# Four last stores on SP's queue, a load and an exp reordered in a network stage, and logits ahead of the first turns of a masked attention

### What does this kernel compute?

```python
h = relu(layernorm(x)); x = x + L0(h, adj)   # 16 heads: seq = h @ W_seq, softmax over neighbours, W_out, elu
h = relu(layernorm(x)); x = x + L1(h, adj)   # twice: A = top-p softmax attention, Xf = R @ Xf, Xa = A @ Xa
                                             # Z += Xf @ U1 + Xa @ U2; then a layernorm of h + Z
h = relu(layernorm(x)); x = x + L2(h, adj)   # 8 heads, then the network:
    # h = elu(att @ Wh)
    # out = relu(enc @ W1.T + b1); out = relu(out @ W2.T + b2); out = relu(out @ W3.T + b3); out = out @ W4.T + b4
h = relu(layernorm(x)); x = x + L3(h, adj)   # masked attention:
    # q, k, v = h @ W.T + b;  z = scale * (q @ k.T) * adj;  z = where(z == 0, -10000, z)
    # out = relu(softmax(z, axis=1) @ v)
```

### What was edited?

SP instead of GpSimd issues the last `seq` store of `adjacency_project` and of `norm_project`, the last `y` store of the first top-attention stage and the last `z` store of the second; the counts that GpSimd waits for at the end shrink by one store. In `mlp_project` the query and key weights are loaded ahead of the third pair and of the first residual rows; ScalarE does the exps of the first two pairs first, then the two copies of turns, and the third exp behind the first relu of the first layer; VectorE does the second elu ahead of the third `lower`. In `masked_attention` all four quarters of the second tile's logits stand ahead of the first tile's turns, and the loop begins one round later.

```diff
--- before.py
+++ after.py
@@ -180,6 +180,7 @@
         mv_done, std_done, h_done, turn_h_done, hT_done, wa_done, wa_out, proj_done, seq_done = (pr.sem(n) for n in (
             "mv_done", "std_done", "h_done", "turn_h_done", "hT_done", "wa_done", "wa_out", "proj_done", "seq_done"))
         order_stats, order_h, order_deg = pr.sem("order_stats"), pr.sem("order_h"), pr.sem("order_degree")
+        end_stored = pr.sem("end_stored")
         block = pr.block()
 
         @block.sync
@@ -206,14 +207,17 @@
                 if t >= RING:
                     sp.wait_ge(h_done, t - RING + 1)
                     load_x(t)
+            sp.wait_ge(seq_done, NT)
+            sp.dma_start(seq_dram[cols(NT - 1, P), :], seq[(NT - 1) % 2][:]).then_inc(end_stored, 16)
+            sp.wait_ge(end_stored, 16)
 
         @block.gpsimd
         def _(pool):
-            for t in range(NT):
+            for t in range(NT - 1):
                 pool.wait_ge(seq_done, t + 1)
                 pool.dma_start(seq_dram[cols(t, P), :], seq[t % 2][:]).then_inc(seq_stored[t % 2], 16)
             for u in range(2):
-                pool.wait_ge(seq_stored[u], 16 * (NT // 2))
+                pool.wait_ge(seq_stored[u], 16 * (NT // 2 - u))
 
         @block.vector
         def _(dve):
@@ -1538,6 +1543,13 @@
                 if last:
                     for u in range(G):
                         load_z(G * g + u, u % 2)
+            if last:
+                sp.wait_ge(z_done, NT + 2)
+                sp.dma_start(z_new[cols(NT - 1, P), :], zo[1][:]).then_inc(end_stored, 16)
+            else:
+                sp.wait_ge(y1_done, NT)
+                sp.dma_start(y_dram[cols(NT - 1, P), :], y1[1][:]).then_inc(end_stored, 16)
+            sp.wait_ge(end_stored, 16)
 
         @block.gpsimd
         def _(pool):
@@ -1557,10 +1569,11 @@
                     pool.wait_ge(ys_done, t + 1)
                     pool.wait_ge(z_stored[u], 16 * n)
                     nc.gpsimd.tensor_tensor(zo[u][:], ys[u][:], Xa[:, t, :], ALU.add).then_inc(z_done, 1)
-                pool.wait_ge(z_done, t + 3)
-                pr.passed(pool)
-                pool.dma_start(z_new[cols(t, P), :], zo[u][:]).then_inc(z_stored[u], 16)
-                if not last:
+                if not (last and t == NT - 1):
+                    pool.wait_ge(z_done, t + 3)
+                    pr.passed(pool)
+                    pool.dma_start(z_new[cols(t, P), :], zo[u][:]).then_inc(z_stored[u], 16)
+                if not last and t < NT - 1:
                     pool.wait_ge(y1_done, t + 1)
                     pr.passed(pool)
                     pool.dma_start(y_dram[cols(t, P), :], y1[u][:]).then_inc(y_stored[u], 16)
@@ -1638,9 +1651,9 @@
             for u in range(2):
                 pool.wait_ge(onward_stored[u], 16 * PASSES * NT // 2)
                 pool.wait_ge(split_stored[u], 16 * NT // 2)
-                pool.wait_ge(z_stored[u], 16 * (NT // 2))
+                pool.wait_ge(z_stored[u], 16 * (NT // 2 - (u if last else 0)))
                 if not last:
-                    pool.wait_ge(y_stored[u], 16 * (NT // 2))
+                    pool.wait_ge(y_stored[u], 16 * (NT // 2 - u))
 
         @block.tensor
         def _(pe):
@@ -2177,7 +2190,7 @@
         turn_done, hT_done, wa_done, wa_out, proj_done, seq_done = (pr.sem(n) for n in (
             "turn_done", "hT_done", "wa_done", "wa_out", "proj_done", "seq_done"))
         order_sum, order_norm, order_h = pr.sem("order_sum"), pr.sem("order_norm"), pr.sem("order_h")
-        arow_stored = pr.sem("arow_stored")
+        arow_stored, end_stored = pr.sem("arow_stored"), pr.sem("end_stored")
         block = pr.block()
 
         @block.sync
@@ -2231,12 +2246,12 @@
                     offset(t + 3)
                 if 0 <= t + 1 < NT:
                     store_y(t + 1)
-                if t >= 0:
+                if 0 <= t < NT - 1:
                     store_seq(t)
             for u in range(4):
                 pool.wait_ge(y_stored[u], 16 * (NT // 4))
             for u in range(2):
-                pool.wait_ge(seq_stored[u], 16 * (NT // 2))
+                pool.wait_ge(seq_stored[u], 16 * (NT // 2 - u))
 
         @block.vector
         def _(dve):
@@ -2420,11 +2435,11 @@
                              (w3s, w3), (w4s, w4.rearrange("(k p) n -> p k n", p=P)), (b1s, b1), (b2s, b2), (b3s, b3),
                              (b4s, b4.broadcast_to([P, D]))):
                 sp.dma_start(dst[:], src).then_inc(w_loaded, 16)
-            load_hid(2)
-            load_x(0)
             for dst, src in ((wqs, wq.rearrange("(k p) n -> p k n", p=P)), (wks, wk.rearrange("(k p) n -> p k n", p=P)),
                              (bqs[:], bq), (bks[:], bk)):
                 sp.dma_start(dst, src).then_inc(qk_loaded, 16)
+            load_hid(2)
+            load_x(0)
             load_hid(3)
             load_x(1)
             sp.dma_start(wvs[:], wv.rearrange("(k p) n -> p k n", p=P)).then_inc(v_loaded, 16)
@@ -2645,12 +2660,11 @@
                     ins = nc.scalar.activation(gT[t % 2][:, m, :], gp[:, m, :], ACT.Identity, bias=small[:, m:m + 1])
                 ins.then_inc(g_out, 1)
 
-            for p in range(3):
+            for p in range(2):
                 exps(p)
-                if p == 0:
-                    copy_m(0)
-                    copy_m(1)
-                    act.wait_ge(w_loaded, 128)
+            copy_m(0)
+            copy_m(1)
+            act.wait_ge(w_loaded, 128)
             for s in range(PAIRS + LAG):
                 ahead, here, late = s + 1 < PAIRS, s < PAIRS, s >= LAG
                 t = 2 * (s - LAG)
@@ -2658,6 +2672,8 @@
                     copy_m(2 * s + 2)
                 if here:
                     relu1(s)
+                if s == 0:
+                    exps(2)
                 if ahead:
                     copy_m(2 * s + 3)
                 if late:
@@ -2750,8 +2766,8 @@
             lower(0)
             lower(1)
             elu(0)
+            elu(1)
             lower(2)
-            elu(1)
             for s in range(PAIRS + LAG):
                 late = s >= LAG
                 t = 2 * (s - LAG)
@@ -2866,9 +2882,14 @@
 
             pe.sem_inc(z_done, 2)
             pe.sem_inc(pv_done, 2)
+            for u in range(2):
+                for n in range(4):
+                    logits(0, u, n)
             for n in range(4):
-                logits(0, 0, n)
-            with pe.Fori(0, NT // 2 - 1) as i:
+                turn(0, 0, n)
+            values(0, 0)
+            step(0, 1)
+            with pe.Fori(1, NT // 2 - 1) as i:
                 step(i, 0)
                 step(i, 1)
             step(NT // 2 - 1, 0)
```

### What does the profiler show before the change?

The page is one execution under the profiler, slowest core; times in us unless marked ns, Lnnn a source line. Parts: engine busy times, 40 slices in busy tenths (PEclk is TensorE's granted clock), DMA queues, the critical chain, the costliest instruction groups (busy, mean ns, idle before and its releaser), DMA issues. The chain is left out here.

```text
span 3529.7 us, 71861 instructions
## 1 busy us (share of the span) xinstructions
PE 3207.8 (91%) x30598; PEld 2245.3 (64%) x30598; DVE 2378.6 (67%) x3566; ACT 1532.0 (43%) x2240; POOL 455.2 (13%) x613
## 2 busy tenths in 40 slices
PE   8799999979877999987899997979999799899999
PEld 6699999944455444435656663559998667444444
DVE  7788988745468988508888890969999643233332
ACT  4677767635443243224534511257776432111111
POOL 1200000001135111105422221300000000000000
PEclk9899999989988999998999998889999899999999
DMA  7541211143253000024412321721110320111110
GB/s 278 159 160 42 54 42 48 25 135 124 97 170 125 18 21 22 18 75 144 164 48 83 116 93 52 309 67 45 31 43 25 120 78 37 75 62 62 62 62 33
DMA packets 206363, 302.51 MB, mean 86 GB/s; under 512 B 116048, under 2 KB 133328, under 8 KB 198752
## 3 DMA queue, kind: packets, MB, share of 16 engines
q1 hardware_dynamic: 179296, 210.08, 18.7%
q0 software_dynamic: 26768, 88.10, 6.5%
HBM read 200.42 MB, written 96.67 MB: 84 GB/s over the span
## 5 line engine op out<-in xcount | busy, mean ns | idle before, releaser
L1705 PE MATMUL o<-Xa,WT 128*128 128x512 f32 x1024 | 445.3, 593 | 0.0
L538 ACT ACTIVATE M<-arow,fac 128x2048 bf16<-128x2048 f32 x192 | 372.2, 1997 | 138.3 <-PE room L716 137.9
L1018 PE MATMUL room<-R,above 128*128 128x195 bf16 x2048 | 403.7, 249 | 16.2 <-DVE under L941 13.3
L716 PE MATMUL room<-R,M 128*128 128x66 bf16 x12288 | 387.9, 193 | 9.4 <-issue 8.2
L716 PEld LDWEIGHTS room<-R,M 128*128 128x128 bf16 x12288 | 385.1, 97 | 11.1 <-issue 9.2
L1731 PE MATMUL zps<-XW,edges 128*128 128x256 bf16 x3072 | 349.8, 277 | 35.2 <-issue 19.5
L1731 PEld LDWEIGHTS zps<-XW,edges 128*128 128x128 bf16 x3072 | 303.9, 99 | 83.8 <-issue 31.4
L1926 DVE SCALAR_TENSOR_TENSOR below<-E,th 128x2048 bf16<-128x2048 f32 x148 | 354.8, 2452 | 1.3
L1705 PEld LDWEIGHTS o<-Xa,WT 128*128 128x128 f32 x1024 | 193.0, 190 | 239.9 <-issue 239.9
L871 ACT ACTIVATE above<-arow,fac 128x1024 bf16<-128x1024 f32 x256 | 277.3, 1141 | 90.4 <-PE room L1018 89.0
L614 DVE TENSOR_TENSOR M<-M,adjT 128x2048 bf16<-128x2048 bf16 x192 | 227.6, 1222 | 63.7 <-ACT M L538 63.7
(11 more groups left out here) (418 smaller groups left out, 5317.2 us busy)
## 6 DMA issues: line engine op xcount, KB each, us to landing
edges<-tiles_dram SPq DMA_DIRECT2D x64, 512.0 KB, 3.9
arow<-arow_dram SPq DMA_DIRECT2D x24, 1024.0 KB, 5.1
raw<-in_adj SPq DMA_DIRECT2D x16, 1024.0 KB, 5.1
a<-in_adj SPq DMA_DIRECT2D x16, 1024.0 KB, 7.1
XW<-parts SPq DMA_DIRECT2D x16, 768.0 KB, 8.4
x<-in_x SPq DMA_DIRECT2D x32, 256.0 KB, 5.2
seq_dram<-seq POOLq DMA_DIRECT2D x32, 256.0 KB, 3.3
seq<-seq_dram SPq DMA_DIRECT2D x128, 64.0 KB, 4.4
```

The source lines that it names most:

```text
L538: nc.scalar.activation(M[(NT * h + j) % NM][:], arow[h % 2][:], ACT.Relu, bias=fac[:, 5, j, h:h + 1], scale=STEEP) \
L716: ins = nc.tensor.matmul(acc[k][:, t % PER].rearrange("p v w -> p (v w)"), M[(NT * h + j) % NM][:, cols(t, P)], R[:, slot, j, p].rearrange ...
L1018: ins = nc.tensor.matmul(acc[k][:, side].rearrange("p q w -> p (q w)"), mask, rows.rearrange("p q w -> p (q w)"), start=(j == 0 and n == 0 ...
L1705: ins = nc.tensor.matmul(o[:], WT[u % 2][:, j, :], Xa[:, j, :], start=(j == 0), stop=(j == NT - 1))
```

### What were the times without the change?

| | us |
|---|---|
| time before, median of 3 runs (3527.22 to 3528.97) | 3527.86 |
| the profiled execution's own time | 3531.47 |
| span of its trace | 3529.7 |
| TensorE matmul (PE) busy | 3207.8 (91%) |
| TensorE weight load (PEld) busy | 2245.3 (64%) |
| VectorE (DVE) busy | 2378.6 (67%) |
| ScalarE (ACT) busy | 1532.0 (43%) |
| GpSimd (POOL) busy | 455.2 (13%) |

### Faster or slower?

Change in run time: -0.44%.

The changed kernel takes 3513.59 us, median of 6 runs (3510.33 to 3514.64), beside 3527.57 us of the kernel before in the same comparison (6 runs): ratio 0.9956, 95% interval 0.9943 to 0.9969, some 14 us less. The two profiled executions differ by 16.9 us of span (3529.7 to 3512.8); the profiled one of before lay 3.6 us above its median in the table of before (3531.47 to 3527.86), the one of after 1.0 us above its own.

A forecast was written before the change was run, and what follows sets the result against it. TensorE, busy for 91% of the span, was taken as the bound, so only its idle time could be won: 4.1 + 2.4 + 1.6 = 8.1 us off 3527.9 gives 3519.8 us, range 3515.0 to 3525.0.

The forecast's parts named there:

- The stage ends: Ends of four stages: last store issued by SP leaves landing and closing in place; 0.4 us each, 1.6 us gained.
- The landing row that the prediction read: Stage ends, rows 3: GpSimd's last store takes 0.54 us to issue and lands 2.3 us after the issue.
- The network stage: Network stage's start: second exp and elu precede two copies and the third pair's load; third turn waits less, 4.1 us gained.
- The claim that the folded weights are there in time: Network stage: the folded weights, loaded earlier, should be there by the time the earlier first layer needs them; no separate size.
- The slow outcome that the prediction feared: Network stage: later third-pair and residual loads stall VectorE and ScalarE before the second layer; 3536 us; slower by over 0.2%: 0.04.
- The masked attention: Masked attention's start: four quarters of second logits fill TensorE's 3.11 us exp wait; 0.7 us lost, 2.4 us gained.
- The 0.7 us: Masked attention: turns without logits between them wait for 0.59 us copies starting 0.82 us behind the turn; 0.7 us lost.

### Why was the prediction wrong in size, and right on where?

The prediction had the change faster by 8.1 us, 3519.8 us; it is faster by 14 us, 3513.59 us. It named three places: the start of the network stage, the first tile of the masked attention, and the ends of four stages.

**The stage ends: the term that failed.** The prediction took 0.4 us for each of four stages, 1.6 us, by the step that an issue by SP leaves the stage's closing in place. That step is wrong. GpSimd drains at the end of each stage, and the drain lasts 82 to 86 ns for every DMA that GpSimd has issued in the stage: 1.37 us for 16, 2.65 us for 32, 5.27 us for 64, 6.58 us for 80. In the kernel before GpSimd waited for its last store to land and only then began to drain, and all engines waited for that. With the last store on SP, whose own drain takes 7 ns, GpSimd begins to drain while that store is still being made or is under way. From the last result to the release of the next stage the four ends took 28.60 us before and 17.32 us after: 11.3 us, seven times the term, and the main cause of the measured outcome. Of these, 2.6 us lie ahead of the last store's landing (an earlier issue and a shorter landing) and 8.7 us behind it. With these four stores alone changed the kernel went from 3531.15 to 3520.74 us (ratio 0.9969, interval 0.9957 to 0.9980), and the ends added up to 17.32 us again.

That it is the number of DMAs and not the last store itself was shown by keeping that store on GpSimd and changing the others. With 15 of the first projection's 16 stores moved to ScalarE, the drain fell to 0.14 us and that end from 4.31 to 3.26 us. With 32 small stores added in the second projection, the drain rose from 2.65 to 5.27 us and that end from 5.95 to 8.57 us.

The part that the prediction did size was small indeed: in the first top attention the store lands 2.3 us after its issue from GpSimd and 2.1 us from SP. The landing row that the prediction read is that of other stores of this stage (`z`, not `y`), with the same 2.3 us. The Trainium skill, in the page "DMA: Bandwidth & Descriptors", section "Specifications", gives about 1 us to the first byte for DMAs from GpSimd and about 0.6 us for those from SP. By that the estimate is 0.4 us a stage; the trace shows 0.2 us for the landing here, and most of the 11.3 us comes from what follows the landing.

In the two top-attention stages the drain still ends the stage after the change: SP's store has landed by 1561.5 in the first, and the release comes at 1564.7. Fewer DMAs from GpSimd there should shorten it further; that was not run. Nor was the stage between the first head attention and the first top attention, which the change leaves alone: before and after, its release comes 10.0 us behind its last result, with a drain of 6.58 us for 80 DMAs behind the landing of GpSimd's last store.

**The network stage: right in mechanism, 4.1 us forecast, 3.35 us in the trace.** The forecast was that the first layer begins 4.1 us earlier once the second pair's exp and elu no longer stand behind copies and a later load. It begins 3.9 us earlier (16.83 to 12.90 us into the stage). Then the clock added and took away. The first layer itself took 5.94 us before and 4.85 us after (granted clock 0.61 and 0.76 of full speed in the stretches 2807.9 to 2814.0 and 2792.9 to 2798.0), and the product of the query and key weights starts 5.0 us earlier. Some 35 us on, behind products of one column, the fourth layer of the second pair took 5.38 us before and 6.59 us after, and the product ahead of it 1.03 and 1.50 us (timelines, before and then after):

```profile
2848.69 1.03 PE L2524 MATMUL vp<-bk,hT 128*128 128x1 f32 x8
2849.58 5.38 PE L2497 MATMUL o<-w,o3s 128*128 128x512 f32 x8
```

```profile
2832.54 1.50 PE L2539 MATMUL vp<-bk,hT 128*128 128x1 f32 x8
2833.89 6.59 PE L2512 MATMUL o<-w,o3s 128*128 128x512 f32 x8
```

TensorE's granted clock in these stretches, before and then after (stretch, its length, TensorE busy and records, granted clock, DMA share, GB/s):

```profile
2850.00:2852.00 2.00, 2.00 (x4) 0.55 0.00 0
2852.00:2854.80 2.80, 2.80 (x6) 0.71 0.00 0
```

```profile
2834.00:2836.00 2.00, 2.00 (x4) 0.50 0.00 0
2836.00:2838.00 2.00, 2.00 (x3) 0.50 0.00 0
2838.00:2840.30 2.30, 2.30 (x4) 0.62 0.00 0
```

The lower of its two levels (0.50 in these rows) lasts longer after the change, and 1.7 us of the 5.0 go back. The 3.35 us are the difference of two traces: in two other kernels with this stage as before it took 250.18 and 247.63 us, in another with both reorderings 245.85 us, so the gain lies between 1.5 and 4.3 us. The claim that the folded weights are there in time held, and it needed the new load order: with the old order and all else changed, TensorE waited 1.28 us for the last of them and the stage took 249.33 us, among the 247.63 to 250.18 us of the stage as before (one trace). The slow outcome that the prediction feared, stalls for the later load of the third pair, did not come: VectorE waits 8.01 us for that load, and TensorE has the first layer and other products to do meanwhile. The 3536 us given for that outcome do not follow from its terms either: two waits of 5.20 us on top of the forecast give 3530.2 us, or 3534.3 us without the network stage's gain.

**The masked attention: right in mechanism, the size right for this pair of traces.** Forecast 2.4 us: 3.11 us of wait filled, 0.7 us given back to copies. The 0.7 us rested on a copy that starts 0.82 us behind its turn; the row's 0.82 us are ScalarE's idle time, and the copy starts 0.68 us behind the turn's start. The product with the values of the first tile begins 2.24 us earlier in the stage, one wait of 0.33 us for a copy has come, and the stage is 2.7 us shorter. That the size came out so well is in part luck, since the wait that was filled differs from trace to trace. In two other kernels with this stage as before it is 4.60 us, as in the one with the four stores alone changed:

```profile
3060.21 1.11 PE L2863 MATMUL tw<-id,e 128*128 128x128 f32 x4 [4.60 <-ACT e L2901]
```

The stage took 487.95 to 489.77 us in three traces without the reordering and 484.90 to 485.68 us in three with it, so the gain lies between 2.3 and 4.9 us.

**The sum.** 11.3, 3.4 and 2.7 us make 17.4 us, and the two traces differ by 16.9 us. That these come so close is in part luck: the four stages as a whole became 9.7 us shorter, since their parts ahead of the ends took 1.6 us more, and the first head-attention stage, which the change does not touch, became 1.8 us shorter. (With the four stores alone changed the four stages were 11.1 us shorter.) The medians differ by 14 us: executions of one kernel scatter by several microseconds (3525.16 to 3534.84 before, in the comparison with the changed kernel), the traced one of before lay 3.6 us above its median, and stages that a change does not touch move too: the first projection took 113.95 us in a kernel whose projection was as before, against 116.16 us in the trace of before. The two reorderings alone measured 8.5 us (5 to 12) with 5.9 us in the trace. So the stage ends are known to some hundredths from the traces, the two reorderings to some 1.5 us each, and none of them as well from the times.

### What carries over to other kernels?

Where a stage ends in a barrier, look at what each engine does between its last result and the release, also at instructions that no view counts as busy. In these traces GpSimd pays about 83 ns at the end of a stage for each DMA that it issued in it, so an engine with a cheap close (SP's 7 ns here) should issue the last store, and GpSimd's own waits should be over before it. A count of GpSimd's DMAs gives the drain's size beforehand, and the gain at each of the four ends, 2.0 to 3.2 us, was 0.1 to 0.6 us more than the shorter of the two that now run side by side, the drain and the last store up to its landing. A head of a stage is worth rereading in the same way: three waits there (a load in front of work that it does not feed, copies in front of an exp, logits behind turns) could be filled with work that was already in the program.

### What did the runs show of the hardware that was not expected?

GpSimd's drain goes by the number of DMAs and not by their size: 64 DMAs drained in 5.27 us both in the first top attention and where 32 of them were stores of 16 rows of 512 B. The stages that the change leaves alone fit too: 6.58 us for 80 DMAs, 2.00 us for 24, 1.35 us for 16. By the drains for 16 and 64 DMAs (1.37 and 5.27 us) it is about 0.07 us and 81 ns for each; for 1 DMA that makes 0.15 us, and 0.14 us was measured.

One drain does not fit. At the start of the first head attention GpSimd issues 16 stores of turned adjacency tiles, each in 2048 pieces of 256 B, and one further store, and waits for none of them; the drain behind them took 32.17 us. Its record begins 0.2 and 1.2 us ahead of those of the last two stores, and it ends 0.2 us behind the landing of the last one (207.71 and 207.53 us). In all six traces it ends 0.17 to 0.18 us behind that landing. So a drain behind stores that were not waited for also lasted until the last of them had landed; it lies under other work of that stage. In every other stage with stores by GpSimd they had landed when the drain began.
